# Adding constant rows to attention scores: one block-diagonal matmul per pair of graphs, or one matmul per graph

### What does this kernel compute?

```python
row_zero = exp_v.sum(-1) == 0
q_exp = jnp.where(row_zero[..., None], 0.0, q[:, None, :])      # q: the condition, one row per graph
vcq = jnp.concatenate([exp_v, q_exp], axis=-1)
self_feat = vcq @ W_self.T + b_self
output = self_feat
for d in range(2):
    A = adj_f if d == 0 else jnp.swapaxes(adj_f, 1, 2)
    A = A[:, :, :20, :]
    vb = A @ w_bias + b_bias
    # _gat_attention(self_feat, A.sum(-1), vb, ...):
    kv = self_feat[:, :20]
    qh = (self_feat @ Wq.T + bq).reshape(B, N, 16, 32)
    kh = (kv @ Wk.T + bk).reshape(B, 20, 16, 32)
    aff = jnp.einsum('bnhd,bmhd->bnhm', qh, kh) / sqrt(32)
    aff = jnp.where(mask, aff, -9e15) + label_bias
    w = softmax(aff); out = (w @ kv per head) @ Wout + bout
    output = output + out
return exp_v + relu(output)
```

### Which lines change?

The two graphs of a pair get a flags tile each (`flags` and `nzm` have 8 places, not 4), with the four used rows of graph b at partitions 4b to 4b+3. `zc` loses its block-diagonal second half: both graphs' rows lie in the same columns, and the flags choose. The opening 320-column matmul of a score tile is replaced by two 160-column ones, each of which ends the sum of its graph. The order of the four constant rows is now by constant, then high or low half, and z_dram has another layout to match, with transfers of the same number and size. The flag rows of a pair are turned by two matmuls, copied by one wider ScalarE operation, and written by two VectorE operations instead of one. Four small tiles of the earlier parts (`cq`, `bq_all`, `v_bias`, `ones`) are declared in the outer scope.

```diff
-    z_dram = nc.dram_tensor("z_dram", [2, 2, DIRS * C, NQ, B * NG], F32, kind="Internal").ap()
+    z_dram = nc.dram_tensor("z_dram", [NQ, DIRS * C * 4, B * NG], F32, kind="Internal").ap()
...
-                    sp.dma_start(v["z_dram"][e, :, :, r, bass.ds(n * HALF, HALF)]
-                               .rearrange("h p (q i) -> q (h p) i", i=Q),
+                    sp.dma_start(v["z_dram"][r, e::2, bass.ds(n * HALF, HALF)].rearrange("c (q i) -> q c i", i=Q),
                                  zt[o:o + MQ]).then_inc(z_stored, 16)
...
-    zz = sb("kv_zz", [P, 2, NK, 2, ZQ], F32R)
+    zz = sb("kv_zz", [P, NK, 2, 2, ZQ], F32R)
...
-            pool.tensor_tensor(zz[:, 1, :, :, 0:MQ], zs[:], zz[:, 0, :, :, 0:MQ].bitcast(F32),
+            pool.tensor_tensor(zz[:, :, 1, :, 0:MQ], zs[:], zz[:, :, 0, :, 0:MQ].bitcast(F32),
                                ALU.subtract).then_inc(z_low, 1)
...
-    flags = sb("flags", [P, AGES, N], F32R)
-    nzm = sb("nzm", [P, AGES, P], BF16)
+    flags = sb("flags", [P, WIN, N], F32R)
+    nzm = sb("nzm", [P, WIN, P], BF16)
...
-    zc = sb("zc", [P, AGES, 2, DIRS * HM], F32R)
+    zc = sb("zc", [P, AGES, DIRS * HM], F32R)
...
-        spread = nzm[:, p.c % AGES, 0:2 * ZK].rearrange("p (b z) -> p b z", z=ZK)
-        nc.vector.tensor_scalar(spread[:, :, 2:ZK], sums[:].unsqueeze(2).to_broadcast([P, 2, 2]), 0.0, None,
-                                ALU.not_equal).then_inc(nz_ready, 1)
+        spread = nzm[:].rearrange("p w z -> p (w z)")
+        for o in (1, 3):
+            a = p.ring * P + o
+            nc.vector.tensor_scalar(spread[:, a:a + P + ZK + 1:P + ZK], sums[:], 0.0, None,
+                                    ALU.not_equal).then_inc(nz_ready, 1)
...
-            sp.dma_start(zc[ZK * b:ZK * b + ZK, p.c % AGES, b, :].bitcast(F32).rearrange("k (h m) -> k h m", m=NG),
-                         v["z_dram"][:, :, :, :, bass.ds(o, NG)].rearrange("e h p r m -> (e h) (p r) m")
+            sp.dma_start(zc[ZK * b:ZK * b + ZK, p.c % AGES, :].bitcast(F32).rearrange("k (h m) -> k h m", m=NG),
+                         v["z_dram"][:, :, bass.ds(o, NG)].rearrange("r (p k) m -> k (r p) m", k=ZK)
                          ).then_inc(zc_loaded[p.par], 16)
...
-        pool.memset(zc[:, 0].bitcast(F32), 0.0).then_inc(zc_cleared, 1)
-        pool.memset(zc[:, 1:AGES].bitcast(F32), 0.0).then_inc(zc_cleared, 1)
+        pool.memset(zc[:].bitcast(F32), 0.0).then_inc(zc_cleared, 1)
...
-            nc.scalar.activation(flags[:, p.c % AGES, :], TURN[:, 0:N], ACT.Copy).then_inc(e_out, 1)
+            nc.scalar.activation(flags[:, p.ring:p.ring + 2, :], TURN[:, 0:2 * N].rearrange("p (b n) -> p b n", b=2),
+                                 ACT.Copy).then_inc(e_out, 1)
...
-            zu = zc[:, p.c % AGES, :, o * NQ * NG:(o + 2) * NQ * NG]
+            zu = zc[:, p.c % AGES, :].rearrange("k (r p m) -> k p r m", r=NQ, m=NG)[:, o:o + 2]
...
-            nc.tensor.matmul(s_bank(t, a).rearrange("p (b x) -> p b x", b=2), flags[:, p.c % AGES, :], zu,
-                             start=True, stop=False)
             for b in range(2):
                 w = 2 * (AGES - 1 - a) + b
                 dst = s_bank(t, a)[:, b * UN:b * UN + UN].rearrange("p (c r m) -> p c r m", c=2, r=NQ)
                 for j in range(C):
                     mm = nc.tensor.matmul(dst, xt[:, j, p.ring + b, :],
                                           kx[:, t.par, :, 2 * j:2 * j + 2, w * NG:w * NG + NG]
-                                          .rearrange("p r c m -> p r c m"), start=False, stop=(b == 1 and j == C - 1))
+                                          .rearrange("p r c m -> p r c m"), start=(j == 0), stop=False)
+                mm = nc.tensor.matmul(dst, flags[:, p.ring + b, :], zu, start=False, stop=True)
             mm.then_inc(pe_s, 1)
...
-            nc.tensor.matmul(TURN[:, 0:N], nzm[:, p.c % AGES, :], identity_b[:], start=True, stop=True).then_inc(pe_e, 1)
+            for b in range(2):
+                mm = nc.tensor.matmul(TURN[:, b * N:b * N + N], nzm[:, p.ring + b, :], identity_b[:],
+                                      start=True, stop=True)
+            mm.then_inc(pe_e, 1)
```

More of the change, by code:

```diff
@@ L126, in build @@
         key_tile = sb("key_tile", [P, 2, 2, 2 * NQ * NG], F32)
+        cq = sb("cq", [P, DIRS * C, B], F32)
+        bq_all = sb("bq_all", [P, DIRS * C], F32)
+        v_bias = sb("v_bias", [P, C], F32)
         identity = sb("identity", [P, P], F32)
@@ L135, in build @@
         v_stored = [sem(f"v_stored{i}") for i in range(4)]
+        ones = sb("ones", [P, P], F32R)
         wkv_low, bk_done, bias_done = sem("wkv_low"), sem("bk_done"), sem("bias_done")
@@ L154, in build @@
             bk_s = sb("bk_s", [P, DIRS * C], F32)
[L155 to L158, removed]
             with ExitStack() as first:
@@ L726, in turn_constants @@
                 dve.wait_ge(z_stored, 16 * 2 * NQ * n)
-            nc.vector.transpose(zt[:], zz[:].bitcast(F32).rearrange("p h c k q -> p (h c k q)")
+            nc.vector.transpose(zt[:], zz[:].bitcast(F32).rearrange("p c h k q -> p (c h k q)")
                                 .rearrange("p (b i) -> p b i", i=Q)).then_inc(z_turned, 1)
@@ L872, in constants_high @@
                 act.wait_ge(z_turned, n)
-            nc.scalar.activation(zz[:, 0, :, :, 0:MQ], zs[:], ACT.Copy).then_inc(z_high, 1)
+            nc.scalar.activation(zz[:, :, 0, :, 0:MQ], zs[:], ACT.Copy).then_inc(z_high, 1)
         def value_out(n, par, m):
@@ L1319, in slot @@
                     sp.wait_ge(pe_s, scored(t.back(1), 3))
-                elif t.n < 2:
-                    sp.wait_ge(zc_cleared, t.n + 1)
+                elif t.n == 0:
+                    sp.wait_ge(zc_cleared, 1)
                 load_constants(sp, t)
@@ L1383, in vector_program @@
         for b in range(2):
-            nc.vector.memset(nzm[:, :, ZK * b:ZK * b + 2], 1.0).then_inc(set_once, 1)
+            for o in (0, 2):
+                nc.vector.memset(nzm[:, b::2, ZK * b + o:ZK * b + o + 1], 1.0).then_inc(set_once, 1)
         def add_masks(t, a):
@@ L1457, in slot @@
                 total_and_mask(dve, g, t.c % 2)
-        dve.wait_ge(set_once, 3)
+        dve.wait_ge(set_once, 5)
         slots(dve, slot, -1)
@@ L1566, in row_sums @@
             if p.back(1).real():
-                act.wait_ge(nz_ready, 2 * p.n)
+                act.wait_ge(nz_ready, 3 * p.n)
             for b in range(2):
@@ L1665, in scores @@
                                           kx[:, t.par, :, 2 * j:2 * j + 2, w * NG:w * NG + NG]
-                                          .rearrange("p r c m -> p c r m"), start=False, stop=(b == 1 and j == C - 1))
+                                          .rearrange("p r c m -> p c r m"), start=(j == 0), stop=False)
+                mm = nc.tensor.matmul(dst, flags[:, p.ring + b, :], zu, start=False, stop=True)
             mm.then_inc(pe_s, 1)
@@ L1703, in flag_rows @@
         def flag_rows(p):
-            pe.wait_ge(nz_ready, 2 * p.n + 2)
-            nc.tensor.matmul(TURN[:, 0:N], nzm[:, p.c % AGES, :], identity_b[:], start=True, stop=True).then_inc(pe_e, 1)
+            pe.wait_ge(nz_ready, 3 * p.n + 3)
+            for b in range(2):
+                mm = nc.tensor.matmul(TURN[:, b * N:b * N + N], nzm[:, p.ring + b, :], identity_b[:],
+                                      start=True, stop=True)
+            mm.then_inc(pe_e, 1)
         def turn_mask(t):
```

### What does the profiler show before the change?

The page is one execution under the profiler, slowest core; times in us unless marked ns, Lnnn a source line. Parts: engine busy times, 40 slices in busy tenths (PEclk is TensorE's granted clock), DMA queues, the critical chain, the costliest instruction groups (busy, mean ns, idle before and its releaser), DMA issues.

```text
span 1800.7 us, 44640 instructions
## 1 busy us (share of the span) xinstructions
PE 1760.4 (98%) x14472; PEld 1595.1 (89%) x14472; DVE 1113.4 (62%) x1812; ACT 947.5 (53%) x1655; POOL 777.2 (43%) x691
## 2 busy tenths in 40 slices
PE   8999999979999999999999999999999999999997
PEld 5899999968988988888888889988888888998885
DVE  2667776866666666666666666666666666666532
ACT  2344444445555555555555555555555555555543
POOL 0444443214444444444444444444444444444444
PEclk9999999979999999999999999999999999999998
DMA  6133334466656554655555556556564655556421
GB/s 212 47 85 85 92 103 111 122 150 168 169 145 171 150 170 135 172 153 155 154 155 157 161 149 188 152 156 169 151 172 143 164 156 155 153 155 182 129 79 57
DMA packets 291516, 258.07 MB, mean 143 GB/s; under 512 B 105968, under 2 KB 221936, under 8 KB 291312
## 3 DMA queue, kind: packets, MB, share of 16 engines
q1 hardware_dynamic: 277920, 244.97, 48.8%
q10 hardware_dynamic: 13392, 10.51, 1.8%
HBM read 199.25 MB, written 56.10 MB: 142 GB/s over the span
## 4 chain that ended last, share of the span: by engine, by line
PE 91%; SPq 2%; issue 2%; DMA 2%; DVE 1%; ACT 1%; POOL 1%; POOLq 0%; ACTq 0%; DVEq 0%
PE bank L1664 29%; PE bank L1678 20%; PE low_banks L939 10%; PE low_banks L1638 9%; PE bank L1699 9%; PE bank L939 5%; PE bank L1691 4%; PE bank L1658 2%; PE bank L486 2%; SPq L1354 1%; PE bank L1706 1%; PE low_banks L462 0%; DMA stage<-in_L_cond_Wq 0%; SPq L658 0%; PE bank L502 0%
## 5 line engine op out<-in xcount | busy, mean ns | idle before, releaser
L1664 PE MATMUL bank<-kx,xt_main 128*128 128x160 f32 x4096 | 599.9, 300 | 0.0
L1664 PEld LDWEIGHTS bank<-kx,xt_main 128*128 128x128 f32 x4096 | 575.8, 191 | 3.0
L1504 POOL TENSOR_TENSOR res<-res,xk 128x512 f32<-128x512 f32 x128 | 163.7, 1279 | 451.5 <-ACT res L1543 451.5
L1561 ACT ACTIVATE wtt<-bank 128x384 f32<-128x384 f32 (+1 forms) x256 | 109.8, 429 | 432.5 <-PE bank L1691 432.5
L1397 DVE TENSOR_TENSOR sc<-bank,masks 128x320 f32<-128x320 f32 x256 | 125.7, 491 | 328.2 <-PE bank L1664 326.2
L1548 ACT ACTIVATE kx<-low_banks 128x1920 f32<-128x1920 f32 (+5 forms) x201 | 306.3, 1524 | 37.4 <-PE low_banks L1638 37.3
L1486 POOL TENSOR_TENSOR sc<-sc,mx 128x640 f32<-128x640 f32 x128 | 160.1, 1272 | 301.5 <-DVE mx L1409 301.5
L1678 PE MATMUL bank<-ws_h,xh_main 128*128 128x512 f32 x512 | 222.1, 434 | 3.5 <-DVE res L1423 3.4
L1638 PE MATMUL low_banks<-key_tile,a_rows 32*128 32x160 f32 (+3 forms) x4288 | 202.8, 315 | 6.4 <-ACT kx L1548 5.8
L1678 PE MATMUL bank<-ws_h,xl_main 128*128 128x512 f32 x512 | 204.7, 400 | 0.0
L1678 PE MATMUL bank<-ws_l,xh_main 128*128 128x512 f32 x512 | 203.2, 397 | 0.0
(11 more groups left out here) (146 smaller groups left out, 2937.6 us busy)
## 6 DMA issues: line engine op xcount, KB each, us to landing
rows_main<-in_x SPq DMA_DIRECT2D x256, 128.0 KB, 3.7
xs<-in_x SPq DMA_DIRECT2D x64, 512.0 KB, 4.7
xk<-in_x SPq DMA_DIRECT2D x64, 512.0 KB, 3.7
res<-c_dram SPq DMA_DIRECT2D x64, 512.0 KB, 5.4
out<-res SPq DMA_DIRECT2D x128, 256.0 KB, 3.4
adj<-in_mask_BxSxSx_ik SPq DMA_DIRECT2D x32, 440.0 KB, 5.3
adj<-in_mask_BxSxSx_ik SPq DMA_DIRECT2D x128, 110.0 KB
vbd<-v_dram SPq DMA_DIRECT2D x768, 10.0 KB
```

The costliest lines, as they stand in the source:

```text
L1504: pool.tensor_tensor(res[:, p.par, b, :], res[:, p.par, b, :], xk[:, p.par, b, :], ALU.add).then_inc(res_ready, 1)
L1664: mm = nc.tensor.matmul(dst, xt[:, j, p.ring + b, :], kx[:, t.par, :, 2 * j:2 * j + 2, w * NG:w * NG + NG] .rearrange("p r c m -> p c r m" ...
```

### How long did it take before?

| | value |
|---|---|
| median of 3 runs | 1801.95 us (1801.59 to 1803.32) |
| profiled execution, its own time | 1803.32 us |
| its span in the trace | 1800.7 us |
| PE busy | 1760.4 us (98%), 14472 matmuls |
| PEld (weight loads) busy | 1595.1 us (89%) |
| DVE / ACT / POOL busy | 1113.4 / 947.5 / 777.2 us |
| share of PE in the chain that ended last | 91% |

### Did it help?

New time over old: 1.0055, so slower.

The kernel after takes 1812.2 us (median of 6 runs, 1811.69 to 1814.22) against 1802.48 us for the kernel before (6 runs beside it). The ratio is 1.0055, with a 95% interval of 1.0045 to 1.0064, so it is slower by about 9.7 us. The profiled execution took 1812.41 us, with a span of 1810.3 us.

What follows compares the result with a forecast made beforehand. The prediction took TensorE's stream to bound the window loop and added the constants split and second flag-row matmul, all else 0: 1802 + 18 + 5 = 1825 us, between 1809 and 1842.

Steps and rivals of the forecast that it cites:

- TensorE as the bound: Window loop: TensorE's stream limits it, busy 997.39 of 1000 us from 700 to 1700 us at granted clock 1.00.
- The split of the constants matmul: Score tiles: one 320-column matmul becoming two of 160 adds 0.07 us a tile, x256 = 18 us.
- charge 0.11 us to both short matmuls of a tile: Score tiles: each new 160-column matmul costs 0.11 us, between 0.075 us at float32r pace and 0.136 us at float32 pace.
- price for a load: Short matmuls: 0.075 us probably cannot hide a weight load, as float32 matmuls of 128 columns with loads come every 0.117 us.
- a case in which all loads hide: Score tiles: weight loads hide entirely, a tile costs 0.15 us as before, and the time is 1807 us.
- a case in which a short float32r matmul runs at the float32 pace: Score tiles: at 0.136 us per short matmul, a tile costs 0.12 us more, x256 = 31, time 1838 us.
- What its stream gains, the span gains: Window loop: time added to TensorE's stream lengthens the span equally; a little more on other engines or queues is hidden.
- The second matmul of the flag rows: Flag rows, 64 times: a second bf16 matmul costs half of the first one's 0.16 us, 5 us in all.
- All else: Wider ScalarE copy, extra VectorE operation, smaller zc clear, equal transfers, moved tiles: beside TensorE's path, 0 us.
- The way to the other side: TensorE stream: halves and second flag matmul slip into slack, xt matmuls start earlier, giving 1801 us; faster had chance 0.03.

### Why was the prediction right in direction and wrong in size?

**The main cause of the slowdown.** The window loop is bound by TensorE's stream. In it, each 160-column float32r matmul on the constant rows (a "short" matmul) streams in 74 ns, less than the 112 ns that the full 128x128 weight load of 4-byte data behind it needs. Where an `xt` matmul or a matmul of the self features (the node's own linear map, L1678 before the change) follows, it ends some 38 ns late: 175 instead of 136 ns, and 269 instead of 231. That makes 182 ns in a time slot of four score tiles, 11.6 us in 64 slots; the second flag-row matmul adds 3.6 us, and a wait that shrinks gives 2.5 us back.

Two runs show that the load sets a floor. With the same split made alone, both halves side by side at the head of a tile, the second half took 112 ns instead of 74 and the kernel 15.3 us more. With four parts of 80 columns each part behind the first still took 112 ns, and the kernel 69.2 us more. Half the columns left the step as it was, so it is no fixed surcharge on a matmul's own time.

The Trainium skill bears on this: its page "TensorE: Matmul & The Clock Gate", in the section "LDWEIGHTS (loading the stationary operand)", gives a load about P / 1.2 ns for P columns, an estimated 107 ns for 128 columns. The 112 ns from load to load in these traces are close to it; the 190 ns with which each such load is recorded are not. The same page, under "Weight-path perf modes — Fast Weight Load (FWL) and DoubleRow", says that fast weight load is on for full-width weights unless they are FP32. The bf16 flag rows agree: their second matmul, with a load of its own, ends 56 ns behind the first, so the 112 ns are not a floor under every matmul.

**TensorE as the bound: right.** The prediction took TensorE's stream for what limits the loop. It was busy 1000.00 of 1000 us after, at a granted clock of 1.00.

**The split of the constants matmul, forecast at 0.07 us a tile and 18 us: too large.** The step that failed was to charge 0.11 us to both short matmuls of a tile. For the one in the middle that is right: 74 + 39 = 113 ns. The one at the tile's end pays only when self features follow, once in a slot of four tiles. Ahead of the transposes of the softmax weights (110 ns before and after) and of the key generation (328 and 328) it costs its 74 ns and nothing more. So a slot pays 4 x (2 x 74 + 39 - 151) + 38 = 182 ns, 0.045 us a tile, 11.6 us in all. Moving the short matmuls from behind the `xt` matmuls to ahead of them, where all are followed by a full load, took the ratio to the kernel before from 1.0055 to 1.0099 (1821.36 us).

The prediction read its price for a load from ten value matmuls in 1.17 us, 0.117 us each. The first of these takes 165 ns and the others 112. It named a case in which all loads hide and the time is 1807 us; they hide behind three of the eight short matmuls of a slot, and not behind the other five. It also named a case in which a short float32r matmul runs at the float32 pace, 0.136 us. That case did not occur, since it takes 74 ns, and its price was misread besides: a float32 matmul stands in the trace as two records, each with its own load, and 0.136 us is one of the two; the matmul takes 0.272 us.

**"What its stream gains, the span gains": wrong for one wait.** Once a slot the value matmuls (softmax weights times values) of the older pair wait for ScalarE's copy of the softmax weights, at the end of the chain of maxima, shift and exponentials. Before the change that wait is 62 ns: the step from key generation to values takes 369 ns, and 307 in the kernel with four parts, where the copy is ready long before it is needed. The wait is one the chain that ended last shows only as a piece of 0.02 us of "issue" and value matmuls of 1.35 us instead of 1.31. The tile ahead of it grew, and the wait shrank: the step from key generation to values went from 369 to 330 ns, 39 ns a slot, 2.5 us. Splitting the constants only in the tile ahead of the wait brought the step to 307 ns and the kernel to 1.0008 of its time; splitting them only in the tile behind it left 369 ns and gave 1.0021. The intervals of these two ratios overlap, but their slots in the traces are 21.75 and 21.82 us long.

**The second matmul of the flag rows, forecast at 5 us: nearly right.** It adds 56 ns, 3.6 us in 64 pairs; by itself, in the kernel before, it cost 4.0 us (ratio 1.0009 to 1.0035).

**All else (wider ScalarE copy, one more VectorE operation, layouts, smaller clear of zc, moved tiles) at 0 us: nothing speaks against it.** The kernel with the whole change and the short matmuls first took 3.2 us more than the kernel with nothing but the split, and the second flag-row matmul accounts for that. Both times are uncertain by more than 3 us; in the traces their slots differ by 0.04 us, less than the 0.056 of the flag-row matmul. No run isolated these parts.

**The sum.** Per slot 182 + 56 - 39 = 199 ns. Two small terms stand beside it: the 21 steps from one self-feature matmul to the next are 1 ns shorter in the mean (233.1 against 234.1), and the first `xt` record of a tile takes 136 to 139 ns where it took 136, 7 ns a slot. That makes 185 ns, and the period of a slot in the trace grew by 181. The growth is less in the last slots, where the tiles run out (0.13, 0.05 and 0.03 us in three of them). Of the 63 intervals from one piece of twelve self-feature matmuls to the next, 61 grew by 10.9 us together. The other two are irregular in the profiled run of the kernel before: one slot of 23.56 us stands among slots of 21.7, while condition rows were loaded, and the last one took 21.84 us where the other kernels have 19.5 to 20.9. The measured 9.7 us has an interval from 8.1 to 11.5, which holds 10.9; the 1.2 us between them are left unassigned. The key generation began 357.1 us behind the first matmul before and 359.4 after, but 356.6 to 359.1 in five kernels that had none of the change but one piece. That is not read as an effect of the change.

**The way to the other side**, that both extra matmuls slip into slack: slack existed, but of 62 ns a slot, against some 240 added.

What stays open is why the transposes and the key generation pay nothing behind a short matmul. The loads of the transposes are recorded with 140 ns where those of the `xt` matmuls have 191, which would fit a shorter load, but no run isolated it. The step to the key generation, 328 ns, is far longer than a load's 112.

### What carries over to other kernels?

Splitting the matmul cost nothing in columns here (2 x 74 ns against 150) but did cost time for weight loads: a part that streams for less than the load of the matmul behind it (here 112 ns for 128x128 of 4-byte data) makes that matmul late, if it is one that cannot hide its load otherwise. Price a short matmul by what follows it, not by itself, and look for its cost in the next piece of the chain. Before adding up what a full engine gains, look for small regular waits in its stream just behind the place of the change: they absorb their own length.

### What did the runs show of the hardware that was not expected?

- A float32r matmul of 160 columns keeps the pace of the long ones: 74 ns, against 150 ns for 320 columns and 39 ns for 80. No slower rate for short ones shows.
- From load to load of full 128x128 weights of 4 bytes, transposes aside, the stream does not go below a median of 112 ns in these runs, whether a float32r matmul of 160 or of 80 columns is streamed (a record of the float32 value matmuls, 128 columns, takes 112 ns too), though a load is recorded with about 190 ns. Two such loads are thus under way at once in the record.
- A float32 transpose of 128 columns ends 110 ns behind the matmul ahead of it, whether that is an xt record of 136 ns or a short one of 74 ns.
